# A two-layer graph network: the nodes' own product moved from the projection stage into the gather stage, and the edge count gathered as a 513th column

### What does this kernel compute?

```python
h = relu(layernorm(x))
# layer 0
h_all = einsum('nd,rdf->nrf', h, rel_W) + rel_b          # 4 relations, 512x512 each
agg = segment_sum(h_all[src, edge_type], dst) / maximum(deg, 1)
x1 = layer_norm(h + h @ self_W + self_b + agg)           # the nodes' own product
f = gelu(x1 @ W1 + b1) @ W2 + b2
x = x + layer_norm(x1 + f)
# layer 1
h = relu(layernorm(x))
fwd = gat_conv(h, src, dst, ...)                         # 4 heads of 64, softmax over incoming edges
bwd = gat_conv(h, dst, src, ...)
x = x + relu(batchnorm(concat(fwd, bwd) @ W_fuse + b_fuse))
```

### Which lines change?

In A the fifth product goes: `p_o`, `o`, the weights and biases have four parts, and the transposed norms `hT` of each block are stored to `turned_rows`. The sort's slots are laid out again for four parts in a step. In B, the blocks of `turned_rows` are loaded again and their product with `self_W` is made on TensorE after every eighth group, to be written to `base_rows` from there. The gathered tiles have a 513th column of ones; the sum is made in two products of 256 and 257 columns, and the one-column product with `ones` goes. The sums are cleared by a copy of half of them on VectorE and one of the other half on ScalarE, in place of one memset; the unpacking of records for layer 1 moves into steps of B. Loops of B are unrolled in full. In C, scores are 8 more columns of each half of the table's weights, so that two products of 264 columns (one for each direction) replace one of 512 and one of 16, and the copies of scores and the stores of tables come later in the step. At the start, `x` is loaded and the first two blocks are normalised ahead of the edges' work.

```diff
 # A: sort_and_project
-        slots, ends = sort_plan(FIRST[0], [0.7, 2.45, 2.45, 2.45, 2.45])
+        slots, ends = sort_plan(FIRST[0], [0.6, 3.3, 3.3, 3.3])
...
+            def keep(k):
+                sp.wait_ge(s_hT, k + 1)
+                sp.dma_start(g["turned_rows"][k * P:(k + 1) * P], hT[:, k % 2]).then_inc(s_keep[k % 2], 16)
...
-                for i in range(R + 1):
+                for i in range(R):
                     if 0 <= q < NB:
-                        dve.wait_ge(s_o, q * (R + 1) + (i + 1))
+                        dve.wait_ge(s_o, q * R + (i + 1))
                         V.tensor_tensor(o[:, u, i * D:(i + 1) * D], p_o[:, i], bias[:, i * D:(i + 1) * D],
                                         ALU.add).then_inc(s_copied, 1)
...
 # B: relational_edges
-        rows = [[sb(ctx, f"rowsB{i}{j}", [P, D]) for j in range(SG)] for i in range(RING)]
+        rows = [[sb(ctx, f"rowsB{i}{j}", [P, W1]) for j in range(SG)] for i in range(RING)]
...
+        OWN_AT, OWN_EVERY = 56, 8
...
+            def turned(n):
+                sp.dma_start(hT[:, n % 2], g["turned_rows"][n * P:(n + 1) * P]).then_inc(s_turned[n % 2], 16)
...
+                sp.dma_start(g["base_rows"][n * P:(n + 1) * P], base[:, n % 2]).then_inc(s_base[n % 2], 16)
...
+                    nc.scalar.copy(half(1), p_zero[:, 1].unsqueeze(1).broadcast_to([P, HALF // 512, 512])).then_inc(s_set, 1)
...
-            V.memset(acc[:, 0:NB * W1], 0.0).then_inc(s_add, 1)
+            V.memset(p_zero[:], 0.0).then_inc(s_set, 1)
...
+                    V.tensor_tensor(base[:, n % 2], p_zero[:, n % 2], own_b[:], ALU.add).then_inc(s_self_out, 1)
...
+                        V.tensor_copy(half(0), p_zero[:, 0].unsqueeze(1).broadcast_to([P, HALF // 512, 512])).then_inc(s_add, 1)
...
-                    T.matmul(p_sum[:, v, 0:D], hot[:, v, j], rows[u][j][:], start=(j == 0), stop=(j == SG - 1))
-                    m = T.matmul(p_sum[:, v, D:W1], hot[:, v, j], ones[:, 0:1], start=(j == 0), stop=(j == SG - 1))
+                    T.matmul(p_sum[:, v, D - HD:D], hot[:, v, j], rows[u][j][:, 0:HD], start=(j == 0), stop=(j == SG - 1))
+                    m = T.matmul(p_sum[:, v, D:D - HD + W1], hot[:, v, j], rows[u][j][:, HD:W1], start=(j == 0), stop=(j == SG - 1))
                 m.then_inc(s_sum, 1)
-
-            run_steps(pe, NG, RING, 0, step)
+                n = (k - OWN_AT) // OWN_EVERY
+                if 0 <= n < NB and (k - OWN_AT) % OWN_EVERY == 0:
+                    pe.wait_ge(s_own, KD)
+                    pe.wait_ge(s_turned[n % 2], n // 2 * 16 + 16)
+                    pe.wait_ge(s_set, CLEAR)
+                    if n >= 2:
+                        pe.wait_ge(s_self_out, n - 1)
+                    for c in range(KD):
+                        m = T.matmul(p_zero[:, n % 2], hT[:, n % 2, c * P:(c + 1) * P], own_w[:, c], start=(c == 0), stop=(c == KD - 1))
+                    m.then_inc(s_self, 1)
+
+            all_steps(NG, RING, 0, step)
...
 # C: relational_nodes
-                    for c in range(KD):
-                        T.matmul(p_g[:], n3T[:, c * P:(c + 1) * P], wg[:, c], start=(c == 0), stop=(c == KD - 1))
-                    for c in range(KD):
-                        i = T.matmul(p_a[:, 0:W16], n3T[:, c * P:(c + 1) * P], wa[:, c].rearrange("p i h -> p (i h)"),
-                                     start=(c == 0), stop=(c == KD - 1))
+                    for c in range(KD):
+                        for d in range(2):
+                            i = T.matmul(p_g[:, d, 0:HG], n3T[:, c * P:(c + 1) * P], wg[:, c, d], start=(c == 0), stop=(c == KD - 1))
...
 # gat_scores
-            for d in range(2):
-                unpack(V, link, bits[:, d], scratch[:], flag[:], bits[:, d], False, d * NPAD, g["local"][:, d])
```

More of the change, by code:

```diff
@@ L62, with run_steps @@
 NEVER = -3.0e38
-def run_steps(eng, total, unroll, lag, step):
-    lead = 1 + (lag + unroll - 1) // unroll
+HG = H * C + 2 * H
+def run_steps(eng, total, unroll, lag, step, least=0):
+    lead = max(least, 1 + (lag + unroll - 1) // unroll)
     for k in range(lead * unroll):
@@ L142, in program @@
             acc = sb(sums, "acc", [P, NB * 2 * TW])
+            node_room = sb(sums, "node_room", [P, COLS])
+            node_local = node_room[:].bitcast(BF16)[:, 0:2 * NTILE_UP].rearrange("p (d c) -> p d c", d=2)
             with ExitStack() as layer0:
@@ L250, in sort_and_project @@
                  "a_sort0 a_sort1 a_turned a_back")
[L251 to L255, removed]
+        (s_x0, s_x1, s_stats, s_mv, s_sd, s_rstd, s_shift, s_h, s_t, s_hT, s_o, s_copied,
+         s_rel0, s_rel1, s_keep0, s_keep1) = sems(
+            ctx, "a_x0 a_x1 a_stats a_mv a_sd a_rstd a_shift a_h a_t a_hT a_o a_copied "
+                 "a_rel0 a_rel1 a_keep0 a_keep1")
+        s_w = sems(ctx, " ".join(f"a_w{i}" for i in range(R)))
         s_sort = [s_sort0, s_sort1]
         s_x = [s_x0, s_x1]
-        s_rel_out, s_base_out = [s_rel0, s_rel1], [s_out0, s_out1]
-        NCONST = 9
-        FIRST, PER_STEP, BURST = [6, 12], 9, 10
+        s_rel_out, s_keep = [s_rel0, s_rel1], [s_keep0, s_keep1]
+        NCONST = 8
+        FIRST, PER_STEP = [7, 13], 10
         units = sort_units()
-        slots, ends = sort_plan(FIRST[0], [0.7, 2.45, 2.45, 2.45, 2.45])
+        slots, ends = sort_plan(FIRST[0], [0.6, 3.3, 3.3, 3.3])
         assert min(at for at, got in slots.items() if any(units[n][0] for n, _ in got)) >= (FIRST[1], 1)
@@ L314, in _ @@
             load(1)
+            for i, name in enumerate(("src", "dst", "edge_type_4")):
+                sp.dma_start(edge[:, i], a[name]).then_inc(s_edge, 16)
             for r in range(R):
@@ L317, in _ @@
                              a["L0_gnn_rel_W"][r].rearrange("(k p) f -> p k f", p=P)).then_inc(s_w[r], 16)
-            sp.dma_start(w[:, :, R * D:], a["L0_gnn_self_W"].rearrange("(k p) f -> p k f", p=P)).then_inc(s_w[R], 16)
-            sp.dma_start(bias[:, 0:R * D], a["L0_gnn_rel_b"].rearrange("r f -> (r f)").partition_broadcast(P)).then_inc(s_bias, 16)
-            sp.dma_start(bias[:, R * D:], a["L0_gnn_self_b"].partition_broadcast(P)).then_inc(s_bias, 16)
+            sp.dma_start(bias[:], a["L0_gnn_rel_b"].rearrange("r f -> (r f)").partition_broadcast(P)).then_inc(s_bias, 16)
+            def keep(k):
+                sp.wait_ge(s_hT, k + 1)
+                sp.dma_start(g["turned_rows"][k * P:(k + 1) * P], hT[:, k % 2]).then_inc(s_keep[k % 2], 16)
             for k in range(2, NB):
                 load(k)
+                keep(k - 2)
+            for k in range(NB - 2, NB):
+                keep(k)
             for u in range(2):
                 sp.wait_ge(s_rel_out[u], 16 * len(range(u, NB, 2)))
-                sp.wait_ge(s_base_out[u], 16 * len(range(u, NB, 2)))
+                sp.wait_ge(s_keep[u], 16 * len(range(u, NB, 2)))
         @block.vector
@@ L341, in _, with norm @@
             V.tensor_scalar(half_past[:], iota_row[:, 0:NB], -1.0, -0.5, ALU.mult, ALU.add).then_inc(s_half, 1)
+            def norm(k):
+                u = k % 2
+                dve.wait_ge(s_x[u], k // 2 * 16 + 16)
+                V.bn_stats(stats[:, u], xin[:, u]).then_inc(s_stats, 1)
+                dve.wait_ge(s_stats, k + 1)
+                if k >= 2:
+                    dve.wait_ge(s_h, k - 1)
+                dve.nop(nofuse=True)
+                V.bn_aggr(mv[:, u], stats[:, u]).then_inc(s_mv, 1)
+                dve.wait_ge(s_sd, k + 1)
+                V.reciprocal(rstd[:, u:u + 1], sd[:, u:u + 1]).then_inc(s_rstd, 1)
+                dve.wait_ge(s_rstd, k + 1)
+                V.scalar_tensor_tensor(shift[:, u:u + 1], mv[:, u, 0:1], -1.0, rstd[:, u:u + 1],
+                                       ALU.mult, ALU.mult).then_inc(s_shift, 1)
+            norm(0)
+            norm(1)
             dve.wait_ge(s_edge, 48)
@@ L431, in _ @@
                     dve.wait_ge(s_rel_out[u], 8 * (q - u))
-                    dve.wait_ge(s_base_out[u], 8 * (q - u))
-                for i in range(R + 1):
+                for i in range(R):
                     if 0 <= q < NB:
-                        dve.wait_ge(s_o, q * (R + 1) + (i + 1))
+                        dve.wait_ge(s_o, q * R + (i + 1))
                         V.tensor_tensor(o[:, u, i * D:(i + 1) * D], p_o[:, i], bias[:, i * D:(i + 1) * D],
                                         ALU.add).then_inc(s_copied, 1)
[L438 to L450, removed]
+                    if i == 0 and 2 <= k < NB:
+                        norm(k)
+                    if i == 0 and k == 1:
+                        dve.wait_ge(s_bias, 16)
                     for d in range(2):
@@ L589, in relational_edges @@
     acc, group_block = g["acc"], g["group_block"]
[L590 removed]
+    iota_row = g["iota_row"]
     sb, ps, sems = g["sb"], g["ps"], g["sems"]
     RING, RP = 4, 2
[L593 removed]
+    W1, HD = D + 1, D // 2
     with ExitStack() as ctx:
[L595 removed]
+        rel_idx, local, in_order = g["rel_idx"], g["local"], g["in_order"]
```

(151 more changed lines are left out.)

117 lines of the change are left out of this document (44 added, 73 removed).

### Where does the old version spend its time?

One profiled execution on the slowest core, in us unless ns is written; L12 is line 12 of the kernel. 1 busy time (PEld: TensorE's weight loads), 2 busy tenths in 40 slices (PEclk: granted clock), 3 DMA queues, 4 the chain that ended last, 5 costly groups with the idle time before them and its releaser, 6 DMA issues. The chain is left out here.

```text
span 6015.5 us, 95828 instructions
## 1 busy us (share of the span) xinstructions
PE 5145.4 (86%) x23609; PEld 3302.0 (55%) x23609; DVE 3980.9 (66%) x8994; ACT 1977.4 (33%) x7014; POOL 2703.0 (45%) x2796
## 2 busy tenths in 40 slices
PE   7999996999999869898989588888888888888897
PEld 3444443555555446565656366666666666666654
DVE  3776776444444444444444698898989989989943
ACT  6211110000000013333333254554545545545534
POOL 0000005777777720000000577777777777777700
PEclk9999998999999989999999799989998989989998
DMA  3222225777777751111111355555555555555713
GB/s 113 93 86 84 84 84 172 210 210 209 209 209 209 205 102 43 50 44 48 43 49 39 88 137 136 136 138 137 137 135 138 138 138 137 138 135 138 137 50 137
DMA packets 314468, 740.91 MB, mean 123 GB/s; under 512 B 63020, under 2 KB 136508, under 8 KB 307708
## 3 DMA queue, kind: packets, MB, share of 16 engines
q0 software_dynamic: 163168, 497.60, 31.2%
q1 hardware_dynamic: 109180, 135.70, 8.5%
q10 hardware_dynamic: 41760, 103.38, 4.4%
HBM read 630.45 MB, written 105.98 MB: 122 GB/s over the span
## 5 line engine op out<-in xcount | busy, mean ns | idle before, releaser
L1117 POOL DMA_INDIRECT rowsE<-gat_rows,stageE x1856 | 1795.0, 967 | 581.2 <-issue 487.9
L656 POOL DMA_INDIRECT rowsB<-rel_rows,stageB x926 | 903.8, 976 | 1252.2 <-ACT stageB L643 948.1
L735 PE MATMUL p_sumB<-rowsB,hotB 128*128 128x512 f32 x1852 | 1018.3, 638 | 169.5 <-DMA rowsB<-rel_rows,stageB 124.7
L1304 PE MATMUL p_sE<-rowsE,hotE 128*128 128x260 f32 x3712 | 993.6, 427 | 0.0
L1176 ACT ACTIVATE rowsE<-rowsE,weightE 128x65 f32<-128x65 f32 x3712 | 915.2, 335 | 6.1 <-issue 1.2
L558 PE MATMUL p_oA<-acc,hTA 128*128 128x512 f32 x1960 | 855.5, 594 | 0.0
L1304 PEld LDWEIGHTS p_sE<-rowsE,hotE 128*128 128x128 f32 x3712 | 769.3, 213 | 135.0
L720 DVE TENSOR_TENSOR acc<-acc,p_sumB 128x513 f32 x463 | 319.3, 690 | 667.0 <-PE p_sumB L736 665.9
L1322 PE MATMUL p_eE<-ident,rowsE 128*8 128x128 f32 x3712 | 502.6, 295 | 280.4 <-DMA rowsE<-gat_rows,stageE 279.5
L558 PEld LDWEIGHTS p_oA<-acc,hTA 128*128 128x128 f32 x1960 | 367.8, 191 | 436.4 <-issue 436.4
L736 PEld LDWEIGHTS p_sumB<-ones,hotB 128*128 128x128 f32 x1852 | 354.3, 191 | 447.4 <-issue 447.4
(11 more groups left out here) (197 smaller groups left out, 6312.5 us busy)
## 6 DMA issues: line engine op xcount, KB each, us to landing
placeE<-local_rows SPq DMA_DIRECT2D x464, 128.0 KB
rel_rows<-acc ACTq DMA_DIRECT2D x49, 1024.0 KB, 3.9
rowsE<-gat_rows,stageE POOLq DMA_INDIRECT x1856
rowsB<-rel_rows,stageB POOLq DMA_INDIRECT x926, 3.7
gat_rows<-tableC ACTq DMA_DIRECT2D x98, 134.0 KB, 2.0
xinA<-in_x SPq DMA_DIRECT2D x49, 256.0 KB, 2.6
base_rows<-acc ACTq DMA_DIRECT2D x49, 256.0 KB, 4.2
xinC<-in_x SPq DMA_DIRECT2D x49, 256.0 KB, 3.5
```

Source lines behind the costliest of these rows:

```text
L656: nc.gpsimd.indirect_dma_start(out=rows[u][j][:], out_offset=None, in_=g["rel_rows"], in_offset=bass.IndirectOffsetOnAxis(ap=stage[:, u, j ...
L735: T.matmul(p_sum[:, v, 0:D], hot[:, v, j], rows[u][j][:], start=(j == 0), stop=(j == SG - 1))
L1117: nc.gpsimd.indirect_dma_start(out=rows[u5][:, t], out_offset=None, in_=g["gat_rows"], in_offset=bass.IndirectOffsetOnAxis(ap=stage[:, u5, ...
L1304: m = T.matmul(p_s[:, i, 0:TW], hot[:, v, i * SG + j], rows[w][:, i * SG + j, 0:TW], start=(j == 0), stop=(j == SG - 1))
```

### How long did it take before?

| | us |
|---|---|
| median of 3 runs | 6009.27 |
| lowest, highest | 6003.82, 6011.12 |
| the profiled execution's own time | 6017.2 |
| its span | 6015.5 |
| TensorE busy in the span | 5145.4 (86%) |
| VectorE busy | 3980.9 (66%) |
| GpSimd busy | 2703.0 (45%) |
| ScalarE busy | 1977.4 (33%) |

### Faster or slower?

Change in run time: -6.6%.

The changed kernel takes 5612.44 us (median; 5607.84 to 5613.42), beside 6008.51 us before: a ratio of 0.934, 95% interval 0.9324 to 0.9356, so 396 us less.

What follows compares the result with a forecast made beforehand. It took TensorE to bound A and GpSimd's gathers to pace B. Savings of 150 (A), 0 (B's product), 20 (clearing), 30 (C) and 20 (start and border) sum to 220 us, giving 5788 us, range 5725 to 5860.

Steps and rivals of the forecast that it cites:

- 30 us for C: Stage C: removing the score products, 32.7 us in 800, at a small price in wider table products, saves 30 us.
- the start and the border before E: Kernel start and border before E: the earlier start and unpacking moved out of the border save about 20 us together.
- The step: Stage A, bound by TensorE: one of five products goes, removing 171 us; 20 given back, so 150 us saved.
- The waits that were forecast: Stage A: with VectorE busy about 84% of the shorter step, some waits for sort and transposes return, costing 20 us.
- the nodes' own product: Stage B, paced by GpSimd's gathers: the product's 171 us, in bursts of 3.5 us, is absorbed at 0 cost.
- The new clearing of the sums: Ahead of B's first additions: 21 us of clearing on VectorE is halved and overlapped, saving about 20 with its surroundings.
- The sum: Whole kernel: the forecast savings total 220 us, with B's product at 0 and the clearing at about 20.
- The rival that was named: A paced by VectorE's sort, saving only 50 us; B's ring stalls, adding 171: about 6060 us; no separate chance given.

### Why was the prediction wrong?

The kernel became 396 us faster; the two profiled executions lie 409 us apart. Of these, 221 us went in stage C (the feed-forward stage) and 181 in stage A, which lost a fifth of its products and starts them earlier; B grew by 11. The main cause is the order of VectorE's program in C: changed alone in the kernel before, it took 180 us off the time. The product that left A comes next: put back into the changed kernel, it costs 158. The prediction had 30 us for C and was wrong there by 190. Its other misses nearly cancelled, which was luck: the start and the border before E brought 18 us more than forecast and E with F 12 that had no term, while B came out 31 us worse.

**Stage C was the step that failed.** The prediction priced only the products that go: 32.7 us of 16-column score products in 800 us, so 30 us over the stage. The copies and stores that the change moves had no term. C's own window before (2450 to 3250 us) had TensorE busy 718 of 800 us at a mean granted clock of 0.95. Those 82 idle us and the lost clock were given no price, and they were worth far more than the products. Three groups of that window show the wait; the last column is the idle time ahead of the group and what ended it, and the 20.2 and 61.6 us of TensorE make up the 82:

```profile
L989 PE MATMUL p_fC<-w2C,hidC 128*128 128x512 f32 x556 | 285.3, 672 | 20.2 <-ACT hidC L930 20.2
...
L974 PE MATMUL p_t3C<-ident,n3C 128*128 128x128 f32 x140 | 23.0, 286 | 61.6 <-ACT n3C L923 61.6
...
L866 DVE COPY tableC<-p_aC 128x4 f32<-128x4 f32 x68 | 7.8, 157 | 197.8 <-PE p_aC L1000 197.8
```

The cause was the order of VectorE's program: the copies of the scores (L866), which wait for the last product of TensorE's step, stood ahead of the work on `z`, the sum that goes into the norms; in the block that was looked at, `z` could have started 4.7 us earlier. The chain from `z` over two norms to the transposes (`p_t3`, L974) then ended 1.7 to 1.9 us after TensorE had run out of work, in each block. With the score copies moved behind that chain, the table stores that follow them moved behind the Gelu, and nothing else changed, the kernel before took 5824.87 us, 180 less, and C lasted 955.4 us instead of 1139.9. With the score copies put ahead of `z` again in the changed kernel, where they wait for ScalarE's table copies too, it took 5851.47 us, 239 more. The table stores stayed behind the Gelu there, so it is the place of the copies and not that of the stores that holds `z` up. So the order carries 184.5 of C's 220.7 us; the other 36 (955.4 - 919.2) fit the merged products that the prediction had priced at 30, though these were not run alone. The moved lines stand in the change; what was missing was a look at who waits for whom in C.

**The clock raised the price of the pauses.** A block before, with its two short pauses (1.74 us ahead of the transposes, 0.59 us ahead of `p_f`), in windows of 3 to 6 us:

```profile
2700.00:2706.00 6.00, 6.00 (x56) 6.00 (x56) 5.25 (x11) 0.83 (x3) 0.00 (x0) 1.00 0.14 46
2706.00:2710.00 4.00, 1.79 (x15) 1.36 (x13) 2.62 (x8) 2.69 (x5) 0.00 (x0) 0.98 0.70 197
2710.00:2713.00 3.00, 2.88 (x4) 1.33 (x5) 0.36 (x2) 2.98 (x11) 0.00 (x0) 0.50 0.00 0
2713.00:2716.00 3.00, 3.00 (x8) 1.32 (x7) 1.42 (x4) 1.43 (x2) 0.00 (x0) 0.96 0.00 0
```

TensorE was busy 1.79 of 4 us, and in the next 3 us the granted clock was 0.50, the 1.2 GHz level. The `p_f` products that follow took 8.67 us; in blocks where the clock stayed up they took 7.13. In 28 of the 49 blocks they took over 8 us. The Trainium skill's page "TensorE: Matmul & The Clock Gate", section "What's actually happening", states that the clock knows two levels only, 2.4 and 1.2 GHz; the trace agrees, with 1.00 and 0.50, where 0.98 and 0.96 are means over their windows. Over 800 us before, these products took 672 ns in the mean, over 750 us of C after 592 ns. With the order alone changed they took 592 as well: the low clock was a result of the pauses and left with them. As an estimate from these rows, of the 184.5 us some 117 were the pauses (82 of 800 us, over C's 1139.9) and some 52 the clock (the `p_f` products of the 49 blocks took 8.09 us in the mean, and 7.03 with the order alone changed).

**Stage A: the product right, the start undersized.** The step said 171 us of products gone, 20 of them given back to waits of the sort, so 150. From A's first product to B's first gather the time went from 903.5 to 753.5 us, 150 less. Putting a fifth product back into the changed kernel moved the end of A by 163.7 us and the time by 158. What was put too low is the start, which shared 20 us with the unpacking. TensorE's first rows before and after:

```profile
28.98 1.08 PE L545 MATMUL p_tA<-ident,hA 128*128 128x128 f32 x4 [28.98 <-ACT hA L498]
41.47 1.12 PE L545 MATMUL p_tA<-ident,hA 128*128 128x128 f32 x4 [11.40 <-ACT hA L498]
42.38 18.13 PE L558 MATMUL p_oA<-acc,hTA 128*128 128x512 f32 x36
```
```profile
7.59 1.09 PE L551 MATMUL p_tA<-ident,hA 128*128 128x128 f32 x4 [7.59 <-ACT hA L504]
10.79 1.12 PE L551 MATMUL p_tA<-ident,hA 128*128 128x128 f32 x4 [2.11 <-ACT hA L504]
11.70 16.46 PE L562 MATMUL p_oA<-acc,hTA 128*128 128x512 f32 x32
```

With `x` and the first two norms ahead of the edges' work, the products start 30.7 us earlier. The waits that were forecast came, about half of them at A's other end, where TensorE now waits 11.7 us for the end of the sort and waited 2.0 before.

**Stage B: mostly absorbed, at a price of 28 us.** The prediction had the nodes' own product at nothing here, since the gathers set B's pace. With a product of 16 columns in its place, which takes some 160 us of work off TensorE, the kernel took 5584.23 us, 28 less. The new clearing of the sums, put at 20 us, shortened the way from B's first gather to its first sum from 30.3 to 8.3 us. The gain came another way than forecast: before, it was not VectorE's additions that were late but the first gather, which took 26.51 us beside the clearing and takes 1.12 now. The two together make B 6 us longer; it measured 11, and two executions of the old stage B differ by 5 (1223.0 and 1218.1 us). The sum had B 20 us shorter.

**The rest.** The unpacking that left the border before E brought 7 us, and E with F 12; the cause of those 12 was not tested. The rival that was named, a sort that sets A's pace and a ring of buffers that stalls in B for the product's full 171 us, did not come about: the fifth product cost its time in A, and B grew by 11 us.

### What carries over to other kernels?

Before pricing the instructions that a change removes, read how long the bounding engine of that stage stands still and what ends its idle time; a reordered line can be worth more than a removed one. On an engine that runs its program in order, a copy that waits for a late product holds up every independent instruction behind it, and here two pauses on TensorE in each block, 1.74 and 0.59 us, cost their own time and, in 28 of 49 blocks, part of the clock after them. Work taken from a stage that TensorE bounds can be nearly free in a stage that gathers pace: some 160 us of products cost 28 there, in bursts of 3.5 us; longer bursts were not run.

### What did the runs show of the hardware that was not expected?

Two gathers of GpSimd took long beside a memset on VectorE, and none did once the memsets were gone. Before, then after (VectorE's clearing and GpSimd's first gathers in B):

```profile
945.85 26.51 POOL L656 DMA_INDIRECT rowsB<-rel_rows,stageB  x1 [942.90 <-ACT stageB L643]
...
950.20 21.01 DVE L666 MEMSET acc<- 128x25137 f32 x1 [5.19 <-issue]
```
```profile
765.22 1.12 POOL L693 DMA_INDIRECT rowsB<-rel_rows,stageB  x1 [762.58 <-ACT stageB L676]
...
766.64 0.95 POOL L693 DMA_INDIRECT rowsB<-rel_rows,stageB  x1 [0.30 <-issue]
766.68 12.96 DVE L789 COPY acc<-p_zeroB 128x12288 f32<-128x12288 f32 x1
767.89 0.94 POOL L693 DMA_INDIRECT rowsB<-rel_rows,stageB  x1 [0.30 <-issue]
```

The gather took 26.51 us and ended 1.15 us after the memset; beside a copy of zeros out of PSUM, gathers took 0.95 us. By its row the memset began 4.35 us after the gather, but VectorE stood idle for 5.19 us ahead of it with nothing in the trace to wait for; counted in, the memset would cover 26.2 us (an estimate from the two rows), about the time of the gather. At the start of E before, a gather of 6.69 us ended in the same way 1.1 us after a memset of 7.14 us, but the gather just ahead of it, which lay within the same memset, took 0.95 us, and those beside two more memsets of that length at most 1.30. With only C's order changed in the kernel before, the same two gathers took 26.52 and 6.69 us; in the changed kernel and its three variants, where copies stand for these memsets, none took over 2 us. The Trainium skill's page "SBUF — State Buffer", section "SBUF: two separate sides", states that VectorE, in modes that use the port it shares with GpSimd, keeps GpSimd from writing the descriptors of its transfers until it is done. The held gathers would fit that if the memset ran in such a mode, which no run here shows; the other ones of E do not. What tells the held gathers from the others stays open.
